# Moving the last normalisation of a tile from GpSimd to ACT in the pair stage of a mixture-of-experts kernel

### Which function is being tuned?

```python
    x = _layernorm(x + _L0_attn_ref(x, ...))
    x = _layernorm(x + _L0_ffn_ref(x, ...))
    x = _layernorm(x + _L1_attn_ref(x, ...))
    x = _layernorm(x + _L1_ffn_ref(x, ...))

def _L1_ffn_ref(x, gate_w, balance_bias, w1, w2):      # 8 experts, 2 active, expert width 256
    gate_scores = sigmoid(einsum('td,ed->te', xf, gate_w) + balance_bias)
    topk_scores, topk_idx = top_k(gate_scores, 2)
    topk_scores = topk_scores / (topk_scores.sum(-1) + 1e-06)
    comb = zeros((T, 8)).at[arange(T)[:, None], topk_idx].add(topk_scores)
    h = silu(einsum('td,ehd->teh', xf, w1))
    return einsum('te,ted->td', comb, einsum('teh,edh->ted', h, w2))
```

### Which lines change?

The function that normalises a tile moves from GpSimd's program to ACT's, as an Identity activation with the same scale and shift. ACT runs it for tile n - 14 at the end of its iteration n, and for the last 14 tiles after the loop. GpSimd keeps only the scatters, each of which waits for its tile's normalisation as before.

```diff
--- before.py
+++ after.py
@@ -1221,6 +1221,7 @@
     out_rows = dram["out"].rearrange("b n c -> (b n) c")
     CODE_MAX = SPARE_BLOCK * 64 + 63
     LAST, STEPS = (N - 1) // G, 13
+    NORM_LAG = G + 6
     block = ctx.enter_context(nc.Block())
 
     def due(g, i):
@@ -1245,23 +1246,11 @@
 
     @block.gpsimd
     def _(pool):
-        def normalise(m):
-            g, j, q = m // G, m % G, m % LATE
-            scalars = ln[g % (LATE // G)]
-            pool.wait_ge(sem["d_shift"], g + 1)
-            if m >= LATE:
-                pool.wait_ge(sem[f"d_out{q}"], 16 * (m // LATE))
-            nc.gpsimd.tensor_scalar(y[q][:, :], res[q][:, :], scalars[:, 1, j:j + 1], scalars[:, 4, j:j + 1],
-                                    ALU.mult, ALU.add).then_inc(sem["d_y_sb"], 1)
-
         pool.wait_ge(sem["d_tails"], 1)
         for p in range(NPAIR):
             row = pool.value_load(tails[0:1, p:p + 1], min_val=p * PAIR_BLOCKS * P, max_val=p * PAIR_BLOCKS * P + NT * P)
             pool.dma_start(dram["paired"][bass.ds(row, P), :], zeros[:, :]).then_inc(sem["d_tails_out"], 16)
-        normalise(0)
         for m in range(N):
-            if m + 1 < N:
-                normalise(m + 1)
             pool.wait_ge(sem["d_y_sb"], m + 1)
             pool.wait_ge(sem["d_dest"], m + 1)
             pool.indirect_dma_start(out_rows, bass.IndirectOffsetOnAxis(dest[m % LATE][:, 0:1], 0), y[m % LATE][:, :], None,
@@ -1317,6 +1306,15 @@
                 expert = (codes >> (6 * (n % 4) + 3 * (1 - e))) & 7
                 nc.scalar.copy(w2_mine[n % 4][:, e:e + 1, :], w2[:, bass.ds(expert, 1), :]).then_inc(sem["d_w2_mine"], 1)
 
+        def normalise(m):
+            g, j, q = m // G, m % G, m % LATE
+            scalars = ln[g % (LATE // G)]
+            act.wait_ge(sem["d_shift"], g + 1)
+            if m >= LATE:
+                act.wait_ge(sem[f"d_out{q}"], 16 * (m // LATE))
+            nc.scalar.activation(y[q][:, :], res[q][:, :], ACT.Identity, bias=scalars[:, 4, j:j + 1], scale=scalars[:, 1, j:j + 1])\
+                .then_inc(sem["d_y_sb"], 1)
+
         for n in range(-1, N):
             if n >= 0:
                 act.wait_ge(sem["d_h_ps"], n + 1)
@@ -1328,6 +1326,10 @@
                     at = (n + 1) // 4
                     codes = act.value_load(packed_codes[0:1, at:at + 1], min_val=0, max_val=(1 << 24) - 1)
                 take_w2(n + 1, codes)
+            if n >= NORM_LAG:
+                normalise(n - NORM_LAG)
+        for m in range(N - NORM_LAG, N):
+            normalise(m)
 
     @block.vector
     def _(dve):
```

### What did one profiled run look like?

How to read it: one execution, slowest core, us unless ns; L and a number is a source line. 1 busy time by engine, 2 the same in 40 slices (tenths; PEclk the granted TensorE clock), 3 DMA queues, 4 the chain that set the end, 5 groups by cost and what they waited for, 6 DMA issues and landing times. The chain is left out here.

```text
span 1005.9 us, 27054 instructions
## 1 busy us (share of the span) xinstructions
PE 804.1 (80%) x8254; PEld 614.3 (61%) x8254; DVE 620.1 (62%) x2813; ACT 539.8 (54%) x1365; POOL 456.6 (45%) x549
## 2 busy tenths in 40 slices
PE   5898889999961999999248888888871599999960
PEld 2565555655651788888226555555551499999960
DVE  3787878888871121122035888888854478888870
ACT  2676666776661243343136777777741366666630
POOL 3456455555553154554400223322333347777775
PEclk8999999999985899999758999999975699999995
DMA  3745234342411343342054422212000677777620
GB/s 88 249 170 138 73 70 89 66 92 60 88 42 37 105 133 111 117 127 90 18 172 154 144 62 65 63 35 60 22 22 22 191 215 215 198 216 207 192 59 1
DMA packets 117806, 107.48 MB, mean 107 GB/s; under 512 B 20949, under 2 KB 93152, under 8 KB 117707
## 3 DMA queue, kind: packets, MB, share of 16 engines
q1 hardware_dynamic: 102363, 76.43, 28.8%
q0 software_dynamic: 12768, 28.00, 7.8%
q10 hardware_dynamic: 2576, 1.87, 0.6%
HBM read 69.75 MB, written 42.75 MB: 112 GB/s over the span
## 5 line engine op out<-in xcount | busy, mean ns | idle before, releaser
L822 POOL DMA_INDIRECT scratch_paired<-c_x,c_place x64 | 62.9, 983 | 205.7 <-DVE c_x L1175 191.1
L533 POOL TENSOR_TENSOR a_prob<-a_prob,a_rinv 128x512 f32<-128x512 f32 x64 | 66.9, 1045 | 124.7 <-DVE a_rinv L497 122.7
L623 POOL DMA_INDIRECT scratch_moe<-b_ys,b_token x80 | 77.7, 971 | 100.5 <-DVE b_ys L695 77.5
L670 ACT ACTIVATE b_hT<-b_ps_h 128x320 f32<-128x320 f32 x128 | 55.9, 437 | 98.7 <-PE b_ps_h L648 87.8
L1292 PE MATMUL d_ps_h<-d_xsT,d_w 128*128 128x128 f32 x728 | 99.9, 281 | 0.0
L1267 POOL DMA_INDIRECT out<-d_y,d_dest x91 | 91.0, 1000 | 16.9 <-POOL d_y L1254 12.1
L1302 PE MATMUL d_ps_y<-d_w_mine,d_hT 128*128 128x128 f32 x728 | 96.7, 276 | 0.0
L1292 PEld LDWEIGHTS d_ps_h<-d_xsT,d_w 128*128 128x128 f32 x728 | 90.0, 195 | 2.5 <-DVE d_xsT L1408 1.5
L1324 ACT ACTIVATE d_hT<-d_ps_h 128x512 f32<-128x512 f32 x91 | 54.3, 597 | 65.8 <-PE d_ps_h L1292 65.8
L1302 PEld LDWEIGHTS d_ps_y<-d_w_mine,d_hT 128*128 128x128 f32 x728 | 89.3, 193 | 0.0
L658 PE MATMUL b_ps_y<-b_w,b_hT 128*128 128x128 f32 x640 | 75.6, 277 | 0.7 <-issue 0.6
(11 more groups left out here) (229 smaller groups left out, 1970.4 us busy)
## 6 DMA issues: line engine op xcount, KB each, us to landing
d_w<-scratch_w_pairs SPq DMA_DIRECT2D x91, 256.0 KB
b_w<-in_w SPq DMA_DIRECT2D x32, 256.0 KB
d_xs<-scratch_paired SPq DMA_DIRECT2D x91, 65.5 KB
scratch_slots<-a_zeros POOLq DMA_DIRECT2D x8, 645.0 KB, 4.4
b_xs<-scratch_slots SPq DMA_DIRECT2D x16, 322.5 KB
a_xT<-in_xT SPq DMA_DIRECT2D x16, 256.0 KB
a_kexp<-a_kT SPq DMA_DIRECT2D x128, 32.0 KB
scratch_moe<-a_zeros POOLq DMA_DIRECT2D x8, 512.0 KB, 4.0
```

The source lines that it names most:

```text
L533: nc.gpsimd.tensor_tensor(e, e, rinv[t][:, :].rearrange("p (h a) -> p h a", a=1) .to_broadcast([P, H0, WIN]), ALU.mult).then_inc(sem["a_no ...
L623: pool.indirect_dma_start(dram["moe"], bass.IndirectOffsetOnAxis(token[par][:, t:t + 1], 0), ys[par][:, t, :], None, bounds_check=NT * P - ...
L670: nc.scalar.activation(hT[par][:, k, HALF * half:HALF * half + HALF], p_h[u % 4][:, 0:HALF], ACT.Gelu_apprx_tanh).then_inc(sem["b_gelu"], 1)
L822: pool.indirect_dma_start(dram["paired"], bass.IndirectOffsetOnAxis(place[q][:, u:u + 1], 0), x3[q][:, u, :], None).then_inc(sem[f"c_scatt ...
```

### How long did it take before?

| | |
|---|---|
| median of 3 runs | 1009.97 us (1008.92 to 1012.53) |
| profiled execution: own time, span | 1007.52 us, 1005.9 us |
| busy over the span: PE, DVE, ACT, POOL | 80%, 62%, 54%, 45% |
| mean granted TensorE clock | 0.907 |
| busy from 900 to 950 us: PE, DVE, ACT, POOL | 49.98, 40.08, 31.57, 37.43 us |
| busy from 972 to 1006 us: PE, DVE, ACT, POOL | 0, 5.62, 0, 20.42 us |

### What was expected?

TensorE was taken to bound the loop (no gain) and GpSimd alone the tail, where scatters at 1.28 us save 5.4 us with the last 11.5 us unchanged: from 1009.97 to 1004.5 us, range 1002.5 to 1007.5.

### Faster or slower?

New time over old: 0.9928, so faster.

The changed kernel takes 1002.53 us (median of 19 runs, 999.51 to 1007.57) against 1008.92 us of the kernel before, timed beside it (19 runs, 1005.26 to 1014.68). The ratio is 0.9928 with a 95% interval of 0.9912 to 0.9944: faster by 0.72%. The two medians lie 6.4 us apart, the two profiled executions 7.24 us (1007.52 and 1000.28). The prediction was 1004.5 against 1009.97, 0.54%, which lies just under the interval of the gain (0.56% to 0.88%), while 1002.53 us lies at the lower end of the predicted range.

A forecast was written before the change was run, and what follows sets the result against it.

The forecast's parts named there:

- GpSimd's backlog in the tail: After TensorE's last product, near 971.7 us: GpSimd alone sets the end, at one normalisation and one scatter per tile, 1.66 us.
- has no wait there that the change could take away, so the loop gains nothing: Pair stage loop: TensorE, busy 49.98 of 50 us, is the limit at a tile per 1.89 us; no gain.
- ACT has room: ACT in the loop: 0.70 us idle before the SiLU takes a 485 ns activation, with about 0.2 us left.
- The feared way to a slower kernel, ACT overfull: Loop: ACT's extra issue and waits exceed 0.2 us; 0.1 us more per tile gives 1014 us; slower: 0.07.
- The tail's size: Tail: tile 90's scatter moves from 994.45 to 989.0 us, 5.4 us saved, 0.54%.
- The forecast period of 1.28 us: Tail: fourteen scatters follow at 1.28 us each, 0.97 busy and 0.31 of issue, 17.9 us in all.
- The start: Tail: ACT normalises tile 76 right behind the last SiLU, ending at 970.51, so its scatter starts at about 971.1 us.

### Why the gain was larger than predicted

In what follows the loop is the stretch from the SiLU of tile 2 to that of tile 90, and the tail that from there to the start of the last scatter.

- **The main cause: GpSimd's backlog in the tail, as forecast.** After TensorE's last product GpSimd alone set the end. With the normalisation gone from it, scatters follow each other every 1.275 us instead of every 1.66 us. Over the last 14 this is 5.1 us; 0.3 us are lost at the start of the tail, and it becomes 4.80 us shorter (24.54 to 19.74 us). With ACT normalising only the last 14 tiles the kernel kept this gain (tail 19.08 us, ratio 0.9944) and nothing of the other (loop 169.89 us, as before).
- **The step that failed: in the loop TensorE "has no wait there that the change could take away, so the loop gains nothing".** The loop gained 2.15 us (169.89 to 167.74 us). TensorE's busy time of 49.98 of 50 us was read as a floor, but its records hid a slower period in two tiles of each group of eight: 2.09 and 2.01 us there, 1.94 and 1.90 after, with 1.89 elsewhere. In those tiles DVE also does the Newton steps for the group's scale and shift. GpSimd's scatter held the third of them (an integer step on 128x8) for 0.4 us (555 ns instead of 153) and, in the next tile, one with two inputs, from 0.17 to 0.44 us. DVE had only about 0.3 us to spare per tile, so its copy of the next rows for TensorE came late. With all normalisations left on GpSimd and only the scatters moved off the steps, the loop took 168.08 us, 1.81 of the 2.15 us. With the normalisations on ACT and a multiply and add put on GpSimd behind each scatter, beside the steps, 1.12 us were lost again. The cause is therefore where GpSimd's operations fall against DVE's, and not that ACT is a better place for the work; that ACT's move also shifted the scatters off the steps was not foreseen.
- **A short hold costs little.** With the normalisations on ACT and the scatters moved onto the integer step, it was held again, nine times out of nine, but only for 0.17 us, and the loop lost at most 0.20 us by it.
- **The Trainium skill bears on this.** Its page "SBUF — State Buffer", section "SBUF: two separate sides", says that DVE and GpSimd share one port pair under an exclusive lock: a DVE operation in a two-port mode is blocked by a GpSimd operation that started first, and one with two SBUF inputs only by a GpSimd operation that reads SBUF. The traces agree on the kinds so far: the integer step with one input was held by a scatter alone (0.33 us), a step with two inputs by a multiply and add of GpSimd (0.31 us), and the long holds of two-input steps (0.44 and 0.51 us) stand only in kernels that have that multiply and add, though during the scatter ahead of it. Beside scatters alone two-input steps took 0.13 to 0.22 us. The traces differ from "for the whole instruction": steps that began 0.07 to 0.27 us into a scatter took their usual 0.15 to 0.17 us. Of later ones the integer step was held to the scatter's end (from 0.38 us on where GpSimd also normalises; beside scatters alone those at 0.36 to 0.43 us passed and those at 0.59 to 0.71 us were held), and the two-input ones, where held, from 0.31 us on and only to 0.82 us.
- **ACT has room: right.** The activation took 491 ns (485 assumed), the SiLU's idle time fell from 0.70 to 0.31 us, and the period outside the Newton tiles stayed at 1.89 us. The feared way to a slower kernel, ACT overfull, did not come.
- **The tail's size: 0.6 us too high, 5.4 forecast and 4.80 measured.** The forecast period of 1.28 us was right. The start was wrong: the first scatter of the tail was taken to follow ACT's normalisation by about 0.2 us, as it follows GpSimd's own (0.17 us). It follows ACT's by 0.79 us (normalisation of tile 75 ends at 967.18, scatter at 967.97), so that tile 76, a period behind, is scattered 1.87 us after the start of the last SiLU and not 1.2. Where GpSimd normalised the tiles up to 76 and ACT the last 14, it was 1.20 us, and the tail saved 5.46 us.
- **The sum.** Tail 4.80, loop 2.15, the start of the stage 0.38, the end 0.01: 7.34 us between the spans of the two profiled executions. The two misses of the forecast partly cancelled, 2.15 us left out of the loop and 0.6 us too many in the tail, and that is why the forecast time came as near as it did. The 0.38 us come before the first normalisation, so no change of work explains them; from the SiLU of tile 0 to that of tile 2 the seven traced executions took 4.36 to 5.25 us, with and without the change. Not settled: how the loop's 2.15 us divide between the integer step and the two-input ones. In each group the distance between the kernels grows by 0.13 to 0.21 us in the tile behind the integer step and by about 0.1 us in the next, behind the held two-input step (in the first of these groups one tile later), which suggests that both count; a kernel that holds only one of them for as long as before was not tried.

### What carries over to other kernels?

An engine that is 100% busy by its records can still run at a slower period in some iterations: compare the start of one instruction per iteration over the whole loop, and look at what its suppliers do in the odd ones. Where DVE has little to spare, look for short DVE operations several times their usual length and see which GpSimd operation is open beside them; moving that operation by a few tenths of a us can be worth nearly as much as removing it (in this loop 1.81 of 2.15 us). For a tail, multiply the backlog by the new period, and take the release from another engine from a row and not from a release within the engine.

### What was unexpected in the hardware?

- A scatter of GpSimd (1.00 us, with a multiply and add on GpSimd behind it) lets DVE's Newton steps pass that begin 0.07 to 0.27 us into it. It held the integer step with one input that began 0.38 to 0.60 us into it until its end, and the steps with two SBUF inputs that began 0.31 to 0.64 us into it until 0.82 us, in all but one case. Why a two-input step is let go at 0.82 us, 0.2 us ahead of the recorded start of that multiply and add, stays open.
- Beside scatters alone (0.97 us) no two-input step was held so, and integer steps that began 0.36 to 0.43 us into the scatter took 0.15 to 0.17 us; those that began 0.59 to 0.71 us into it were held until its end. Why the two kinds of kernel differ stays open.
- The multiply and add (0.44 to 0.49 us) holds as well: of the 35 Newton steps in all the traces that began 0.20 to 0.30 us into it, of one input or two, 34 were held to its end, and those that began from 0.32 us on took their usual time.
- A scatter alone takes 0.97 us and 1.275 us from start to start; with a multiply and add between scatters it takes 1.00 us.
- From the end of ACT's normalisation to the start of the scatter it releases 0.79 us pass, against 0.17 us behind GpSimd's own.
